# Two hand-overs of a language-model tower: an earlier row buffer, finer waits, and unread transposes

**Profiler page.** The page is one execution under the profiler, slowest core; times in us unless marked ns, Lnnn a source line. Parts: engine busy times, 40 slices in busy tenths (PEclk is TensorE's granted clock), DMA queues, the critical chain, the costliest instruction groups (busy, mean ns, idle before and its releaser), DMA issues.

```text
span 1272.8 us, 26955 instructions
## 1 busy us (share of the span) xinstructions
PE 1158.5 (91%) x10082; PEld 906.3 (71%) x10098; DVE 874.3 (69%) x1603; ACT 693.1 (54%) x1322; POOL 451.9 (36%) x587
## 2 busy tenths in 40 slices
PE   7999967999999988999899999489999999978887
PEld 4566545777777467888688888368888888745665
DVE  1441116899999484546466666479999999869997
ACT  2122317888888322324554554157767777656664
POOL 0100012333331117754400000456556564157664
PEclk9899987999999998999999999689999999999999
DMA  7333134545671013220233333211110110000011
GB/s 260 116 116 112 71 115 154 171 134 163 190 233 40 2 50 137 104 75 1 67 100 100 105 104 100 71 30 32 30 35 26 36 31 14 2 5 30 30 34 38
DMA packets 64333, 103.92 MB, mean 82 GB/s; under 512 B 9104, under 2 KB 47680, under 8 KB 63696
## 3 DMA queue, kind: packets, MB, share of 16 engines
q1 hardware_dynamic: 50800, 58.14, 13.9%
q0 software_dynamic: 13408, 44.05, 10.9%
HBM read 60.22 MB, written 41.94 MB: 80 GB/s over the span
## 4 chain that ended last, share of the span: by engine, by line
PE 68%; POOL 7%; issue 7%; ACT 7%; DVE 6%; DMA 4%; SPq 2%; POOLq 0%; ACTq 0%; DVEq 0%
PE banks L825 7%; PE banks L833 5%; PE banks L783 4%; PE banks L854 4%; PE banks L867 4%; PE banks L657 4%; PE banks L648 3%; POOL fpq L604 3%; PE banks L842 2%; PE banks L680 2%; DMA ex<-placed_x 2%; PE banks L1002 2%; PE banks L1004 2%; PE banks L1003 2%; PE banks L934 2%
## 5 line engine op out<-in xcount | busy, mean ns | idle before, releaser
L1516 DVE TENSOR_REDUCE rmax<-banks 128x16 f32<-128x2048 f32 x64 | 146.7, 2292 | 57.4 <-PE banks L783 57.3
L825 PE MATMUL banks<-ident,prob 128*128 128x128 f32 x1024 | 138.8, 279 | 15.4 <-ACT prob L1159 11.8
L1159 ACT COPY prob<-banks 128x512 f32<-128x512 f32 x256 | 137.8, 592 | 18.8 <-PE banks L825 18.3
L1523 DVE TENSOR_TENSOR prob<-banks,rmax 128x2048 f32<-128x2048 f32 x64 | 146.5, 2288 | 1.1
L513 POOL DMA_INDIRECT yrow<-placed_y,place x64 | 63.4, 991 | 199.8 <-DMA placed_y<-ey 184.0
L1186 ACT ACTIVATE prob<-prob 128x2048 f32<-128x2048 f32 x64 | 122.7, 1916 | 19.0 <-DVE prob L1523 19.0
L825 PEld LDWEIGHTS banks<-ident,prob 128*128 128x128 f32 x1024 | 111.8, 141 | 29.3 <-ACT prob L1159 18.9
L560 POOL DMA_INDIRECT placed_x<-mxn,place x64 | 63.9, 999 | 46.2 <-DVE tile_expert L1698 27.0
L466 POOL DMA_INDIRECT record<-qkv_table,idx x32 | 30.5, 952 | 139.3 <-PE banks L854 125.4
L498 POOL TENSOR_SCALAR k_pair<-kv,minus_z,half_s 128x256 f32<-128x256 f32 x64 | 38.6, 608 | 111.4 <-DVE kv L1542 111.4
L1275 ACT ACTIVATE hid<-banks 128x512 f32<-128x512 f32 x32 | 19.1, 598 | 98.8 <-PE banks L934 87.9
(11 more groups left out here) (232 smaller groups left out, 3054.9 us busy)
## 6 DMA issues: line engine op xcount, KB each, us to landing
placed_x<-zeros SPq DMA_DIRECT2D x8, 1152.0 KB, 7.4
ex<-placed_x SPq DMA_DIRECT2D x72, 128.0 KB, 2.2
placed_y<-ey SPq DMA_DIRECT2D x72, 128.0 KB, 1.7
qkv_table<-trec SPq DMA_DIRECT2D x16, 512.0 KB, 2.6
w_sb<-in_w SPq DMA_DIRECT2D x10, 512.0 KB, 5.2
wst<-in_w_gu POOLq DMA_DIRECT2D x4, 1024.0 KB, 6.2
out<-resid SPq DMA_DIRECT2D x32, 128.0 KB, 1.7
w_sb<-in_w SPq DMA_DIRECT2D x10, 256.0 KB, 4.2
```

Of the source, the lines that this page charges most:

```text
L825: mm = pe.transpose(PS[:, 4 + r % 2, c * P:(c + 1) * P], prob[:, b, 4 * r + c, :], ident[:])
L1159: nc.scalar.copy(prob[:, b, 4 * r:4 * r + 4, :].rearrange("p a n -> p (a n)"), PS[:, 4 + r % 2, :]).then_inc(a["pT"], 1)
L1516: dve.tensor_reduce(rmax[:], sc, AX.X, ALU.max).then_inc(a["rmax"], 1)
L1523: dve.tensor_tensor(prob[:, b], sc, spread(rmax[:], P), ALU.subtract).then_inc(a["shifted"], 1)
```

**Old kernel.**

- median of 3 runs: 1275.09 us
- profiled execution, its time: 1274.82 us
- its span: 1272.8 us
- TensorE (PE) busy, share of the span: 1158.5 us, 91%
- VectorE (DVE) busy, share: 874.3 us, 69%
- PE's last down projection of the shared experts ends: 608.67 us
- the last residual add of the shared experts ends: 609.48 us
- first weight cast behind it on ScalarE (1.04 us, and 0.61 us for the second): 609.50 us
- first up projection of the routed tiles starts: 613.30 us
- PE idle ahead of the first transpose of layer 1 (817.73 us): 11.66 us
- PE's stretch 860 to 880 us: 20.00 us busy, clock 1.00
- GpSimd's first rstd of layer 1, behind three pairs of gathers: 816.51 us
- the first routed add, when the first pair of gathers has landed: 813.02 us
- two transposes of 128x128 in the tiles, start to start: 0.11 us
- granted clock 842 to 845 us, first scores of the second block: 0.50

**Task.**

```python
h = h + _L0_ffn_ref(_layernorm(h), ...)      # mixture of experts
h = h + _L1_attn_ref(_layernorm(h), ...)     # attention, quantized keys and values

def _L0_ffn_ref(x, gate_w, gate_bias, w1, w3, w2, sw1, sw3, sw2):
    scores = softmax(xt @ gate_w.T)
    _, idx = top_k(scores + gate_bias, 2)                # 2 of 8 experts
    for e in range(8):
        h = silu(xt @ w1[e].T) * (xt @ w3[e].T)
        y = y + gate_e[:, None] * (h @ w2[e].T)          # routed
    z = silu(xt @ sw1.T) * (xt @ sw3.T) @ sw2.T          # shared
    return y + z

def _L1_attn_ref(...):
    q, k, v = split(lora_linear(hidden_states, w_attn, b_attn, la_attn, lb_attn), 3)
    k, v = fake_quant(k, ...), fake_quant(v, ...)
    attn = softmax(where(causal, q @ k.T / 4, -inf))     # 16 heads of 16
    return lora_linear(attn @ v, w_proj, b_proj, la_proj, lb_proj)
```

**Change tried.**

- `ex`, the row buffer of the routed tiles, is allocated behind the shared experts' buffers and no longer shares their space; the tile loads wait only for the scatter.
- TensorE waits for the last `hid` product of the shared experts ahead of the tiles' transposes, and for the last residual add only at the first tile's down projection. ScalarE waits for the last down projection.
- In layer 1, for the first blocks, the moments are ended ahead of the next block's first routed add.
- Behind the tiles TensorE makes 45 transposes of the identity into a bank that nothing reads, waits for the first gathered rows, and makes 30 more.

```diff
@@ buffers: shared experts (s_), routed tiles (e_)
                     sw2_lo = sb("sw2_lo", [P, NS, KI, D], F32R, at=s_)
+                    ex = sb("ex", [P, 2, D], at=s_)
...
-                ex = sb("ex", [P, 2, D], at=e_)
@@ SyncE
             sp.wait_ge(scattered, 16 * TOP * SEQ)
-            sp.wait_ge(S["resid"], G * NS * GS)
@@ TensorE, attention(layer 1)
                     pe.wait_ge(T["y"], NT)
+                    keep_busy(45)
+                    pe.wait_ge(y_gathered[0], 2 * 16)
+                    keep_busy(30)
...
+            def keep_busy(n):
+
+                for i in range(n):
+                    pe.transpose(PS[:, 3, 0:P], ident[:], ident[:])
@@ TensorE, ahead of the tiles
-            pe.wait_ge(S["resid"], G * NS * GS)
+            pe.wait_ge(S["hid"], G * NS * KI)
@@ TensorE, tile_down(j, b)
                         pe.wait_ge(w_lo, 2 * NS + 2 * j + 2)
+                    if j == 0:
+                        pe.wait_ge(S["resid"], G * NS * GS)
@@ ScalarE, ahead of the tiles
-            act.wait_ge(S["resid"], G * NS * GS)
+            act.wait_ge(S["down_psum"], G * NS * 2)
@@ VectorE, attention(layer 1), step(s, b)
                     moments(s + 4, b)
-                    routed_add(s + 5, 1 - b, 0)
+                    if s >= -2:
+                        routed_add(s + 5, 1 - b, 0)
                     seen(dve, a["moments"], s + 4, 1, 2)
                     moments_end(s + 4, b)
+                    if s < -2:
+                        routed_add(s + 5, 1 - b, 0)
                     routed_add(s + 5, 1 - b, 1)
```

**Forecast.** Outside two hand-overs TensorE was taken as the bound, so time won there should last to the end. 2.3 us at the first and 5.2 us at the second sum to 7.5 us: 1267.5 us, range 1263.5 to 1271.5.

**Effect.** The kernel needs nearly the same time, 0.43% less.

| | before | after |
|---|---|---|
| median of 18 runs each, in turn on the same chip | 1273.97 us | 1268.73 us |
| lowest and highest | 1269.07, 1276.62 | 1263.16, 1273.46 |
| ratio, with its 95% interval | | 0.9957, 0.9947 to 0.9967 |
| span of the profiled execution | 1272.8 us | 1266.7 us |
| its mean granted clock | 0.973 | 0.977 |

The change makes the kernel faster by 0.43%, 5.5 us of 1274 (4.2 to 6.8 us by the interval).

A forecast was written before the change was run, and what follows sets the result against it.

The forecast's parts named there:

- First hand-over: Shared experts to routed tiles: first up projection starts near 611.5 instead of 613.5, 1.8 us; with its clock, 2.3 us in all.
- possible 1.3 us: First up projection of the tiles: if the half clock between 613.4 and 616.6 goes, up to 1.3 us more.
- the 1.65 and 0.38 us: ScalarE at the tiles' start: 1.65 us of weight casts and 0.38 us of tile copy set the pace.
- six loads: Ahead of the routed tiles: six tile loads are in flight long before, so TensorE transposes tile 0 right behind its last down projection.
- Ending the moments sooner brings nothing: Start of layer 1: first transpose stays at 817.7, since GpSimd reaches its rstd at 816.5 behind the third pair of gathers.
- The 75 transposes fit into the idle time, the first real one is not delayed: Tiles to layer 1's attention: 75 x 0.11 = 8.3 us fit into 11.66 us idle; first real transpose stays at 817.7.
- Then the projections run at full clock: 5.2 us: Start of layer 1: projections fall from 3.80 to 2.07 and 2.06 to 1.10 us per step; 5.2 us counted.
- the clock may still fall once: Fill of layer 1: TensorE works only some 60% of it, so one fall of the clock stays possible.
- the 5.4 us up to the first scores: Start of layer 1: two steps of full-clock projections, plus 0.3 us of transposes per step, give 5.4 us.
- the 1.4 us that the forecast left open for the second block's scores: Layer 1, scores at 842 to 845, also at half clock: may give 1.4 us or not.
- The way to the other side: Tiles to layer 1: clock falls anyway, transposes take 0.22 us each, end 5 us late; 1278 us; chance of slower 0.04.

**Why the prediction was right in its number, and where its steps missed.**

The prediction was 1267.5 us, 7.6 us below the time before, with a range of 1263.5 to 1271.5; measured were 1268.73 us and a ratio of 0.9957, 5.5 us. Direction and range hold; of the steps, one was too small, one too large, and one was wrong.

**The main cause** of the measured 5.5 us is two gains of about 3 us each, as the traces have them. (1) The routed tiles start earlier behind the shared experts. With the buffer and the finer waits alone the kernel took 1270.66 us against 1275.14 (ratio 0.9965, 0.9953 to 0.9977), and from the last down projection to the first `etanh` of the tiles the five traces with these waits take 4.68 to 5.73 us, 4.96 on average, where the two without take 7.87 and 7.84: 2.9 us. (2) The transposes spare half clock at the start of layer 1 (75 unread ones behind the last tile). With them alone the kernel took 1271.64 us against 1275.14 (ratio 0.9958, 0.9941 to 0.9975). From the last tile to the scores of the sixth block the three traces without transposes take 72.15, 72.64 and 73.31 us, the four with 75 of them 71.61, 69.86, 68.91 and 67.23: on average 3.3 us less. The sum of both averages, 6.2 us, lies in the interval of 4.2 to 6.8. The mean granted clock over all runs says the same of the second part: 0.971 before, 0.973 with the waits alone, 0.979 with the transposes alone and with the whole change. That is 20 us less at half clock ((0.979 - 0.971) x 2 x 1270), of which much was idle time anyway. In the single traces the half clock from the last tiles to the sixth block's scores is 27, 31 and 34 us without transposes and 3 to 17 us with them.

**First hand-over: "I count 2.3 us".** The mechanism was right, the term too small: the first pair of traces showed 3.2 us, the average is 2.9. ScalarE's casts start 0.3 us behind the last down projection instead of 1.1, and its copy of the first tile no longer waits 1.03 us for the transposes, so the first up projection starts 2.99 us behind it instead of 4.91: 1.9 us, against 1.8 forecast. The rest is that projection's clock, of whose possible 1.3 us I had counted 0.5: where the clock is full, it takes 1.7 us from its start to `etanh` instead of 3.0 (612.70 - 611.01 against 616.26 - 613.30), where it dips again, 2.7 us (613.24 - 610.50, with the waits alone). Two details were wrong. The forecast put the start of that projection at 613.5 us before, where the trace has 613.30, and the 1.65 and 0.38 us that it named end at 610.7, not at its 611.5: the rest, 0.44 us of VectorE's `exT_lo` and the two transposes behind it, it did not name. And not six loads can be under way ahead of the tiles, but two, since `ex` has two buffers. Two are all that the start needs.

**"Ending the moments sooner brings nothing."** Right. With the old order put back the kernel took 1266.97 us beside 1267.90 with the new one, and the first real transpose comes 4.75 us behind the first routed add instead of 4.63: GpSimd makes `rstd` only behind its third pair of gathers.

**"The 75 transposes fit into the idle time, the first real one is not delayed."** Right in every trace: at full clock TensorE still waits 1.1 to 1.2 us for the first normalized block behind them, and 0.57 us with the transposes alone, where they began at half clock. From the last tile to that first real transpose it takes 11.5 to 11.7 us in all eight traces.

**"Then the projections run at full clock: 5.2 us."** This is the step that missed. It took the clock as settled by the transposes: full through the fill, in which layer 1's first blocks enter the attention, once they had run. In the first trace of the change it fell 13 us behind the last tile, in the first projection (3.01 us instead of 2.05), and again at 834 us for 6.8 us, so that of 5.2 us only 0.5 were left up to the sixth block's scores; in a second trace of the same program, with the same gaps to within 0.1 us, it held until 833.6 us, and the gain was 4.9 us. The average over four traces is 3.3 us. What was missing in the forecast was a chance on that term; "the clock may still fall once" stood in the text, but of the 5.4 us up to the first scores the sum kept 5.2. The 5.4 itself was a little too large. It counts 2.69 us of projections twice (with the 0.3 us of transposes that it names per step it would be 6.0), but before the change the second step's small projection already ran at full clock (1.10 us at 833.31 us). From the last tile to the first scores it took 28.47 us before and 23.49 in the second trace, where the clock held: 5.0 us is all there was. And the 1.4 us that the forecast left open for the second block's scores came in no trace: in all eight these take 2.05 us, where the first block's take 1.09.

The Trainium skill, "TensorE: Matmul & The Clock Gate", section "What's actually happening", says that the activity monitor runs free of the kernel, so that the same kernel shows different counts of slow matmuls from run to run, by the monitor's phase at its start. The traces agree that it varies, here in the middle of a kernel: in the fill, ahead of the first scores, one trace of the change has 10 us at half clock and the other none. That the phase decides it is not shown by them.

**The way to the other side.** I feared 5 us if the clock falls in spite of the transposes. With the transposes alone it had fallen before they began, and 75 of them took 10.53 us, not the 16.5 that 0.22 us each make, for the clock rose after 4.4 us of them. The first real transpose was not held up. The price did not appear.

**What no step spoke of.** 2.0 of the 6.1 us between the first two traces lie in the 72 tiles, where TensorE waits for 7 late tile loads before and 4 after (3.4 to 3.9 us from issue to landing, where the median of all 72 is 2.2 and 2.1). In the second trace of the change it meets 6 and takes 189.90 us, as long as before (189.85), so the gain is not sure to come. But over the five traces with the early start the tiles take 188.5 us on average, against 189.9 in the two with the old one: 1.4 us less. Eight traces don't tell whether that is chance.

**What stays open.** The waits alone gave 4.5 us (2.9 to 6.0) and the transposes alone 5.3 us (3.2 to 7.5), which together is more than the 5.5 us of both (4.2 to 6.8; 5.6 in the repetition). Multiplied, the two ratios give 0.992, and the change measured 0.9957 and then 0.9956, outside what the two intervals leave the product (about 0.990 to 0.994 by an estimate from them). So the parts fall short of their sum, or one of them was measured too large: for the transposes alone, seven runs, the medians differ by 3.5 us and not by 5.3. Nor do the traces settle it. They show no wait that one part brings back behind the other; the averages of the two hand-overs make 6.2 us, but with the 1.4 us in the tiles 7.6. Whether 94 transposes (ratio 0.9939, 0.9923 to 0.9955) are better than 75 is within the spread of these runs. Why a tile load is late in one run and not in another was not tried.

**What to carry to other kernels.**

Where TensorE waits long (here 11.7 us) ahead of a stage in which it alternates with other engines, unread transposes in the idle time can pay, and cost nothing if they end before its next work is ready; count their worth as a chance, not as a sum, since one trace may show a dip and the next none. Where one stage hands over to the next, look for the wait on the last step of the old stage's epilogue that only a shared buffer makes necessary; then give each engine the earliest event that frees what it writes. And compare more than one trace of a kernel, by landmarks, before a stretch that the change doesn't touch is explained.

**What the runs showed of the hardware.**

- The granted clock rose from 0.50 to 1.00 while TensorE did nothing but transposes of 128x128 in fp32. They had begun at 805.71 us, after the clock had fallen at 803.3 us in the gaps of the last tiles; it was 0.50 from 806 to 810 us and 0.99 on average from 810 to 815. The Trainium skill, "TensorE: Matmul & The Clock Gate", section "Part 4: PE-mode transpose", says that transposes in TensorE's transpose mode don't count as busy time for the clock in the same way and don't bring it to full speed. For the transposes of this kernel, which the trace records as matmuls, the measurement says otherwise, and it decides: 94 of them in a row also held the clock at 1.00 from 801 to 812 us. Whether they are the mode that the page means, no run shows.
- With TensorE idle from 805.9 us on, the kernel before lost its full clock 2 us later (807.9 us) and had it back at 831.8 us, after two projections at half speed (3.78 us each instead of 2.05).
- The clock fell in the change's first trace at 813.9 us, with no gap longer than 1.32 us in the 13 us before, and did not in the second, with gaps of the same size.
